# MLP chunks in pairs: scaling, maxima, silu and left-tap addition over two chunks at once

### What is the reference?

```python
x = x + tanh(g_xattn) * attention(layernorm(x), ctx)     # 16 heads of 64, 512 tokens, width 512
x = x + tanh(g_ffn) * ffn(layernorm(x))

def ffn(x):                                    # x [512 tokens, 512]
    h = bit_linear(x, w1)                      # 2048 hidden
    h = depthwise_conv1d(h.T, conv_w, conv_b).T   # 3 taps along the tokens, per hidden channel
    return bit_linear(silu(h), w2)

def bit_linear(x, w):                          # forward values
    s = 127 / max(max(abs(x), axis=-1), 1e-5)  # one scale per token: the maximum over all channels
    xq = clip(round(x * s), -128, 127) / s
    r = 1 / max(mean(abs(w)), 1e-5)
    wq = clip(round(w * r), -1, 1) / r
    return xq @ wq.T
```

### What does the change do?

Scaling, silu, left-tap addition and maxima are issued once for two chunks, over two neighbouring banks or tiles. Hidden chunks have three slots of two banks (banks 4 and 5, 6 and 7, 2 and 3), and turned chunks have one slot of two banks (0 and 1). The tap products on ScalarE and the right taps on VectorE stay one chunk each. The orders of the four engines are stated in pairs: the maxima follow the scaling by three pairs, silu follows the tap products by two, and the transposes follow the matmuls by four. Six tiles instead of three hold convolution results.

```diff
--- before.py
+++ after.py
@@ -145,8 +145,9 @@
 
 
 
-UP_BANKS, MAX_BANKS, CONV_BUFS = 4, 4, 3
-TURN_LATER, MAX_LATER, SILU_LATER, TAP_LATER = 5, 5, 2, 1
+PAIRS, SLOTS = FC // 2, (4, 6, 2)
+CONV_BUFS = 2 * len(SLOTS)
+TURN_LATER, MAX_LATER, SILU_LATER = 4, 3, 2
 LAST_CHUNKS = 4
 DVE_ROUNDS = 2
 
@@ -201,8 +202,7 @@
         turned = banks[:, 4:6].rearrange("p q (c k) -> p q c k", c=TC)
         proj, head_out = banks[:, 6], banks[:, 7]
         token_acc = [banks[:, b] for b in (6, 0, 1, 2)]
-        up_acc, misc, up_spread_acc = banks[:, 4:4 + UP_BANKS], banks[:, 7], banks[:, 3]
-        max_acc = [banks[:, b] for b in range(MAX_BANKS)]
+        misc, up_spread_acc, max_acc = banks[:, 7], banks[:, 3], banks[:, 0:2]
 
 
         x_sb = sb("x_sb", [P, TC, D], F32)
@@ -248,7 +248,7 @@
             xn, xq = sb("xn", [P, TC, D], F32, mlp), sb("xq", [P, TC, D], BF16, mlp)
             xqT = sb("xqT", [P, DC, S], BF16, mlp)
             up_scale = sb("up_scale", [P, S], F32, mlp)
-            chunk_max = sb("chunk_max", [P, TC, FC], F32, mlp)
+            chunk_max = sb("chunk_max", [P, FC, TC], F32, mlp)
 
         consts_in, ident16_in_sb, half_set, ones_set, bias_scaled, gates_done = (
             sem(n) for n in ("consts_in", "ident16_in_sb", "half_set", "ones_set", "bias_scaled", "gates_done"))
@@ -339,7 +339,16 @@
 
         def hidden(f):
 
-            return up_acc[:, f % UP_BANKS]
+            return banks[:, SLOTS[f // 2 % len(SLOTS)] + f % 2]
+
+        def hidden_pair(p):
+
+            at = SLOTS[p % len(SLOTS)]
+            return banks[:, at:at + 2]
+
+        def conv_pair(p):
+            at = 2 * p % CONV_BUFS
+            return slice(at, at + 2)
 
         OUT_AT = FC - TC
         w1q_flat = w1q[:].rearrange("p c f -> p (c f)")
@@ -482,10 +491,13 @@
                 if t < TC - 1:
                     scale_w2(W2_SCALES[t + 1])
 
-            for f in range(FC - 1):
-                pool.wait_ge(right_added, f + 1)
-                tile, left = conv[:, f % CONV_BUFS, 1:S], left_tap[:, f % CONV_BUFS, 1:S]
+            for p in range(PAIRS - 1):
+                pool.wait_ge(right_added, 2 * p + 2)
+                tile, left = conv[:, conv_pair(p), 1:S], left_tap[:, conv_pair(p), 1:S]
                 pool.tensor_tensor(tile, tile, left, ALU.add).then_inc(conv_done, 1)
+            pool.wait_ge(right_added, FC - 1)
+            tile, left = conv[:, (FC - 2) % CONV_BUFS, 1:S], left_tap[:, (FC - 2) % CONV_BUFS, 1:S]
+            pool.tensor_tensor(tile, tile, left, ALU.add).then_inc(conv_done, 1)
             for f in range(DVE_ROUNDS, FC):
                 pool.wait_ge(act_scaled, f + 1)
                 pool.tensor_scalar(act_out[:, f], act_out[:, f], 1.0, ROUND, ALU.mult, ALU.add).then_inc(act_rounded, 1)
@@ -694,29 +706,30 @@
 
             def tap_products(f):
 
-                act.wait_ge(hidden_done, f + 1)
+                p = f // 2
+                act.wait_ge(hidden_done, p + 1)
                 if f < FC - 1:
-                    wait(act, conv_done, f + 1 - CONV_BUFS)
+                    wait(act, conv_done, p + 1 - len(SLOTS))
                     act.activation(left_tap[:, f % CONV_BUFS, 1:S], hidden(f)[:, 0:S - 1], ACT.Copy, scale=taps[:, f, 0:1])
-                wait(act, act_done, f + 1 - CONV_BUFS)
+                wait(act, act_done, p + 1 - len(SLOTS))
                 act.activation(conv[:, f % CONV_BUFS], hidden(f), ACT.Identity, bias=conv_bias[:, f:f + 1], scale=taps[:, f, 1:2]).then_inc(products_done, 1)
 
-            def silu(f):
-                if f < FC - 1:
-                    act.wait_ge(conv_done, f + 1)
-                else:
+            def silu_pair(p):
+                act.wait_ge(conv_done, p + 1)
+                if p == PAIRS - 1:
                     act.wait_ge(last_conv_done, 1)
 
-                if f < FC // 2:
-                    act.wait_ge(w2_ready, f + 1)
-                act.activation(act_out[:, f], conv[:, f % CONV_BUFS], ACT.Silu).then_inc(act_done, 1)
-
-            for f in range(FC):
-                tap_products(f)
-                if f >= SILU_LATER:
-                    silu(f - SILU_LATER)
-            for f in range(FC - SILU_LATER, FC):
-                silu(f)
+                if p < PAIRS // 2:
+                    act.wait_ge(w2_ready, 2 * p + 2)
+                act.activation(act_out[:, 2 * p:2 * p + 2], conv[:, conv_pair(p)], ACT.Silu).then_inc(act_done, 1)
+
+            for p in range(PAIRS):
+                tap_products(2 * p)
+                tap_products(2 * p + 1)
+                if p >= SILU_LATER:
+                    silu_pair(p - SILU_LATER)
+            for p in range(PAIRS - SILU_LATER, PAIRS):
+                silu_pair(p)
             for f in range(DVE_ROUNDS, FC):
                 act.wait_ge(act_rounded, f + 1 - DVE_ROUNDS)
                 act.activation(act_q[:, f], act_out[:, f], ACT.Copy, bias=-ROUND).then_inc(act_q_done, 1)
@@ -945,11 +958,12 @@
                 add_attention(t)
                 token_step(t)
 
-            def scale_hidden(f):
-                dve.wait_ge(up_done, f + 1)
-                if f == 0:
+            def scale_pair(p):
+                dve.wait_ge(up_done, p + 1)
+                if p == 0:
                     dve.wait_ge(up_scale_done, 1)
-                dve.tensor_tensor(hidden(f), hidden(f), up_scale[:], ALU.mult).then_inc(hidden_done, 1)
+                both = up_scale[:].rearrange("p (a s) -> p a s", a=1).to_broadcast([P, 2, S])
+                dve.tensor_tensor(hidden_pair(p), hidden_pair(p), both, ALU.mult).then_inc(hidden_done, 1)
 
             def add_right(f):
                 dve.wait_ge(products_done, f + 1)
@@ -960,24 +974,25 @@
                     dve.wait_ge(right_added, FC)
                     dve.scalar_tensor_tensor(tile[:, 1:S], hidden(f)[:, 0:S - 1], taps[:, f, 0:1], tile[:, 1:S], ALU.mult, ALU.add).then_inc(last_conv_done, 1)
 
-            def largest(f):
-
-                dve.wait_ge(max_turned, f + 1)
-                dve.tensor_reduce(chunk_max[:, :, f], max_acc[f % MAX_BANKS].rearrange("p (t k) -> p t k", t=TC), AX_X, ALU.max,
+            def largest(p):
+
+                dve.wait_ge(max_turned, p + 1)
+                dve.tensor_reduce(chunk_max[:, 2 * p:2 * p + 2], max_acc.rearrange("p a (t k) -> p a t k", t=TC), AX_X, ALU.max,
                                   apply_absolute_value=True).then_inc(max_read, 1)
 
-            for f in range(FC):
-                scale_hidden(f)
-                if f >= MAX_LATER:
-                    largest(f - MAX_LATER)
-                if f >= TAP_LATER:
-                    add_right(f - TAP_LATER)
-            for f in range(FC - TAP_LATER, FC):
-                add_right(f)
-            for f in range(FC - MAX_LATER, FC):
-                largest(f)
-            dve.wait_ge(max_read, FC)
-            chain.then(dve.tensor_reduce(down_max[:], chunk_max[:], AX_X, ALU.max))
+            for p in range(PAIRS):
+                scale_pair(p)
+                if p >= 1:
+                    add_right(2 * p - 2)
+                    add_right(2 * p - 1)
+                if p >= MAX_LATER:
+                    largest(p - MAX_LATER)
+            add_right(FC - 2)
+            add_right(FC - 1)
+            for p in range(PAIRS - MAX_LATER, PAIRS):
+                largest(p)
+            dve.wait_ge(max_read, PAIRS)
+            chain.then(dve.tensor_reduce(down_max[:], chunk_max[:].rearrange("p f t -> p t f"), AX_X, ALU.max))
             chain.then(dve.tensor_scalar(down_step[:], down_max[:], QUANT_EPS, 1 / 127, ALU.max, ALU.mult))
             dve.reciprocal(down_inv[:], down_step[:]).then_inc(down_inv_done, 1)
             dve.wait_ge(down_gain_done, 1)
@@ -1199,28 +1214,30 @@
                 pe.matmul(banks[:, 5, 0:P], ones[:], ones[:], start=True, stop=True)
             turn_tokens(3)
             pe.wait_ge(xqT_done, TC)
-            def turn_chunk(f):
-
-                pe.wait_ge(act_done, f + 1)
-                if f == 0:
-
-                    pe.wait_ge(up_scale_done, 1)
-                wait(pe, max_read, f - MAX_BANKS + 1)
-                for t in range(TC):
-                    mm = pe.transpose(max_acc[f % MAX_BANKS][:, t * P:(t + 1) * P], act_out[:, f, t * P:(t + 1) * P], ident)
+            def turn_pair(p):
+
+                pe.wait_ge(act_done, p + 1)
+                wait(pe, max_read, p)
+                for a in range(2):
+                    for t in range(TC):
+                        mm = pe.transpose(max_acc[:, a, t * P:(t + 1) * P], act_out[:, 2 * p + a, t * P:(t + 1) * P], ident)
                 mm.then_inc(max_turned, 1)
 
             pe.wait_ge(w1_even, W1_PIECES // 2)
             pe.wait_ge(w1_odd, W1_PIECES // 2)
-            for f in range(FC):
-                wait(pe, right_added, f + 1 - UP_BANKS)
-                for c in range(DC):
-                    mm = pe.matmul(hidden(f), w1q[:, c, f * P:(f + 1) * P], xqT[:, c], start=(c == 0), stop=(c == DC - 1))
```

(16 more changed lines are left out.)

### What does the profiler show before the change?

How to read it: one execution, slowest core, us unless ns; L and a number is a source line. 1 busy time by engine, 2 the same in 40 slices (tenths; PEclk the granted TensorE clock), 3 DMA queues, 4 the chain that set the end, 5 groups by cost and what they waited for, 6 DMA issues and landing times.

```text
span 275.9 us, 4199 instructions; the slowest of 8 cores (270.7 to 275.9 us)
## 1 busy us (share of the span) xinstructions
PE 243.7 (88%) x1378; PEld 184.2 (67%) x1378; DVE 204.4 (74%) x350; ACT 197.8 (72%) x407; POOL 147.7 (54%) x176
## 2 busy tenths in 40 slices
PE   8299998999999999999999896785999788956895
PEld 8278786797798788787887774564887634424342
DVE  0782688889899879797979876265566389997944
ACT  1263688978979778789788974487467599991560
POOL 0394407737249368469768255179433057661650
PEclk9869999999999999999999999797999999995599
DMA  6995244656518423322431009018000000000003
GB/s 146 296 286 132 76 153 125 205 170 192 189 40 305 135 97 114 115 83 90 149 104 38 0 2 362 18 38 328 19 1 0 2 0 0 0 0 2 0 0 152
DMA packets 14069, 28.73 MB, mean 104 GB/s; under 512 B 1632, under 2 KB 1760, under 8 KB 13536
## 3 DMA queue, kind: packets, MB, share of 16 engines
q1 hardware_dynamic: 14048, 28.47, 31.9%
HBM read 27.41 MB, written 1.05 MB: 103 GB/s over the span
## 4 chain that ended last, share of the span: by engine, by line
PE 57%; DVE 22%; ACT 9%; issue 4%; DMA 3%; POOL 2%; SPq 0%; ACTq 0%; DVEq 0%
PE banks L1030 12%; PE banks L1115 8%; PE banks L1074 6%; PE banks L1023 6%; PE banks L1083 6%; PE banks L1229 6%; PE banks L1097 4%; PE banks L1098 4%; DMA ct_raw<-in_ctx_t 3%; DVE conv L957 3%; DVE ptL L800 3%; DVE banks L952 3%; ACT probs L548 3%; DVE chunk_max L966 3%; PE banks L1048 2%
## 5 line engine op out<-in xcount | busy, mean ns | idle before, releaser
L445 POOL TENSOR_SCALAR probs<-probs,inv_sum 128x512 f32<-128x512 f32 x64 | 43.9, 698 | 65.1 <-DVE inv_sum L795 65.1
L548 ACT ACTIVATE probs<-banks,neg_max 128x512 f32<-128x512 f32 x64 | 43.7, 695 | 6.9 <-DVE neg_max L790 6.7
L556 ACT CAST ptH<-banks 128x512 fp32r<-128x512 f32 x64 | 34.6, 591 | 18.9 <-PE banks L1083 10.9
L800 DVE TENSOR_TENSOR ptL<-banks,ptH 128x512 fp32r<-128x512 f32 x64 | 41.0, 682 | 9.3 <-ACT ptH L556 8.7
L790 DVE TENSOR_REDUCE neg_max<-banks 128x2 f32<-128x1024 f32 x32 | 38.6, 1215 | 3.1 <-PE banks L1074 3.1
L1083 PE MATMUL banks<-consts,probs 128*128 128x128 f32 x256 | 34.1, 274 | 4.1 <-DVE ptL L800 4.1
L1083 PEld LDWEIGHTS banks<-consts,probs 128*128 128x128 f32 x256 | 29.1, 140 | 10.3 <-issue 5.6
L1097 PE MATMUL banks<-ptH,vHL 128*128 128x512 f32 x64 | 26.9, 420 | 1.5 <-DVE context L808 1.3
L488 POOL TENSOR_TENSOR conv<-conv,left_tap 128x511 f32<-128x511 f32 x15 | 19.0, 1269 | 15.7 <-DVE conv L957 15.7
L1098 PE MATMUL banks<-ptL,vHL 128*128 128x512 f32 x64 | 26.0, 406 | 0.0
L1115 PE MATMUL banks<-acts,cH 128*128 128x512 f32 x64 | 22.0, 417 | 3.1 <-DVE acts L882 3.1
(11 more groups left out here) (130 smaller groups left out, 583.2 us busy)
## 6 DMA issues: line engine op xcount, KB each, us to landing
prep<-in_w SPq DMA_DIRECT2D x48, 256.0 KB, 3.0
stage<-in_wk SPq DMA_DIRECT2D x8, 256.0 KB, 4.1
stage<-in_wq SPq DMA_DIRECT2D x8, 256.0 KB, 4.0
stage<-in_wv SPq DMA_DIRECT2D x8, 256.0 KB, 3.6
stage<-in_wo SPq DMA_DIRECT2D x8, 256.0 KB, 4.3
act_out<-in_w SPq DMA_DIRECT2D x2, 1024.0 KB, 7.2
act_q<-in_w SPq DMA_DIRECT2D x2, 1024.0 KB, 7.4
x_sb<-in_x SPq DMA_DIRECT2D x2, 512.0 KB, 6.6
```

The lines of the kernel that those rows point to most:

```text
L445: pool.tensor_scalar(tile, tile, inv_sum[:, u % 2, q:q + 1], 1.0, ALU.mult, ALU.mult).then_inc(probs_done, 1)
L548: act.activation(probs[:, u % 2, q], scores[:, u % 2, q], ACT.Exp, bias=neg_max[:, u % 2, q:q + 1], accum_out=row_sum[:, u % 2, q:q + 1]). ...
L556: act.copy(pt_tile(ptH, u, q), turned[:, q]).then_inc(pt_high, 1)
L800: dve.tensor_tensor(pt_tile(ptL, u, q), turned[:, q], pt_tile(ptH, u, q).bitcast(F32), ALU.subtract).then_inc(pt_low, 1)
```

### How long did it take before?

| What | Value |
| --- | --- |
| Time, median of 3 runs | 278.11 us (277.69 to 279.06) |
| The profiled execution's own time | 277.7 us |
| Span of the slowest core in it (core 5) | 275.9 us |
| Spans of all cores | 270.7 to 275.9 us |
| TensorE busy | 243.7 us (88%) |
| VectorE busy | 204.4 us (74%) |
| ScalarE busy | 197.8 us (72%) |
| GpSimd busy | 147.7 us (54%) |
| Up projection starts | 219.24 us from the start of the span |
| Down projection starts | 256.09 us |

### Did it help?

Slower: a run takes 1.8% more time than it did.

The kernel with chunks in pairs takes 283.0 us (median of 6 runs, 282.36 to 283.47) against 278.13 us (277.28 to 279.06, 6 runs): a ratio of 1.0182, with a 95% interval of 1.0147 to 1.0217. It is slower by 4.9 us. In some executions some of the cores run at a lower clock and the kernel takes 5% or more longer; the times of kernels here are of executions without that, as their median where there are several.

A forecast was written before the change was run, and what follows sets the result against it. VectorE was taken to set the pace where the change acts. Filling 2 us, minus 1.2 saved, plus 3.6 at the end made 4.4 us more, taken as 3.9 for the clock: 282.0 us, range 279.2 to 285.6.

The forecast's parts named there:

- VectorE sets the pace, and a pair saves little: Where the change acts: VectorE bounds at 3.7 us a pair; two-bank instructions save 0.05 to 0.1 us each, about 1.2 us.
- Filling the stage costs something: Start of the hidden stage: first scaling waits for eight matmuls instead of four; 2 us lost, shorter instructions give back 1.2.
- The end of the stage is the main cause: End of the hidden stage: turning and maximum of pairs alternate in one slot, 8.4 us instead of 4.8, 3.6 more.
- The clock: Turns at the stage's end: at full clock each a microsecond shorter, so 3.9 us taken instead of 4.4.
- The strongest way to the other side: Hidden stage: silu and maxima keep ahead, end overlaps as before, only saved fixed costs count, 277.3 us; chance of faster 0.07.

### Why was the prediction right, and where a size was off?

The direction, the mechanism and the range held: 282.0 us was forecast, within 279.2 to 285.6, and 283.0 us measured, against 278.1 before. The main cause is that the turned chunks have one slot of two banks at the end of the hidden stage, where the eight transposes of a pair and its maximum have to alternate. With a second slot there, and nothing else changed, the kernel took 278.9 us.

That the total came within 1.0 us is in part luck, as misses in both directions partly cancelled. The hidden stage grew by 5.4 to 5.7 us where the forecast had 4.4, cut to 3.9 for the clock; the filling cost less than forecast and the end more; and the stretch after the stage gave back 0.9 us on the slowest cores, which the forecast had not counted. Each point by itself:

- **VectorE sets the pace, and a pair saves little.** It was said that a VectorE pair of chunks costs 3.7 us and that two-bank instructions save 0.05 to 0.1 us each, 1.2 us in all. Measured: 3.57 instead of 3.70 us a pair. Scaling went from 2 x 0.60 to 1.14 us and the maximum from 2 x 0.59 to 1.13, 0.05 to 0.06 us each, at the low end of what was forecast: sixteen of them make about 0.9 us. The forecast's rows compared unlike lengths: 1.18 us is from the start of one maximum to the start of the third, 1.215 us from the start of one instruction to its own end. A single maximum takes 0.68 us to its end and 0.59 to the next start, so 0.09 had to come off, which gives 0.055. The Trainium skill (Vector Engine (DVE) Microarchitecture Reference, section 5.2, Measured stream behaviour on trn2) puts the fixed cost of a VectorE instruction at about 75 ns after overlap; this case's trace has 0.05 to 0.06 us for an instruction saved, near it and somewhat lower.
- **Filling the stage costs something.** Forecast: 2 us, less the 1.2 that shorter instructions give back. The last of the taps (the second one of chunk 15) ends 30.95 us after the copy of the tokens before and 32.04 after on the slowest cores, so 1.1 us net where 0.8 was forecast. But 0.76 us of this is no filling: it is VectorE's wait for the turn of pair 4, which ran at the half clock. On cores 0, 2 and 4 that turn ran at the full clock, and the last tap ended 31.2 us after the copy, only 0.25 later than before. With the eight times 0.13 us that the shorter instructions gave back, filling cost about 1.3 us there, less than the 2 forecast. The wait moved to the end instead: from the last tap to the final reduction these cores took 8.5 us, the slowest core 8.0, and before it was 3.4. With the scaling alone back to single chunks the first maximum came 1.4 us earlier in the stage, and the stage took 38.0 to 38.2 instead of 39.7 to 40.0 us.
- **The end of the stage is the main cause.** The forecast was that turning and maximum of pairs alternate in one slot, and that the end grows from 4.8 to 8.4 us. That is the mechanism that the runs show: with turned pairs 5 and 7 in two other banks, and all pairing kept, the kernel took 278.9 us, 1.0045 times before instead of 1.0182; and with nothing but the maxima of the kernel before taken in pairs from one slot of two banks, it took 281.9 us, 1.0169 times before. In that last kernel the hidden stage grew by 4.1 to 4.5 us on five cores; on the other three it grew by 5.7 to 5.8, since their clock also fell early in the stage.
- **The term that was mis-sized is this end.** From the end of the tap of chunk 14 to the final reduction it took 9.4 us, not 8.4 (250.2 to 259.6). The last two alternations were about right in size, 6.6 us (252.99 to 259.57) against 6.4 forecast, but about 2 us were set for all that comes ahead of them. It was 2.8 us: two more taps on VectorE (250.2 to 251.6), the maximum of pair 5 (1.24) and 0.14 to the next turn. The single rows of before, 0.67, 0.67 and about 1.2 us, already add up to 2.5. The forecast also let the alternation begin with pair 5. It began with pair 4: its turn came 2.5 us after TensorE's work before, its maximum waited 0.76 us for it, and pair 5 was turned only when that maximum was taken, at 249.65, to end at 251.60, just when the last tap did.
- **The clock.** The rows of before had 0.50 (1.2 GHz) for this stretch, and the forecast nevertheless took half a microsecond off, in case that it was full. It was at half for the last three turns on every core and for the turn of pair 4 on five of eight. With 10 and then 6 small matmuls into an unused bank (fillers) in the gaps ahead of each turn it stayed at full, turn to turn fell from 3.34 to 2.48 us, and the kernel took 279.8 us (1.008 times before), still with one slot. So slot and clock carry the loss together: the alternation leaves gaps of 1.4 us in TensorE's work, the clock is at half throughout this stretch, and the turns that everything waits for take 1.96 us instead of 1.1. The Trainium skill (TensorE: Matmul & The Clock Gate, Part 1) gives two states of the array's clock, 1.2 GHz when idle and 2.4 GHz when busy; the granted clocks of 0.50 and 1.00 here agree.
- **The strongest way to the other side** was that maxima keep ahead and the end overlaps, at 277.3 us. (With the 1.2 us that the shorter instructions were said to save it would be 276.9.) It did not come about, and even with the second slot the kernel stayed 0.45% above before. By the stage's length that rest is filling, since second slot and single scaling together bring it to 34.8 us against 34.3; for the whole time of the kernel this stays open, with a single execution of that kernel at 279.2 us, no lower than the 278.9 of the second slot alone.
- **Not forecast** was that the down projection gives something back: on the slowest cores the stretch from the final reduction to the end took 19.7 instead of 20.6 us. Over the cores it is 20.2 to 20.9 us before, and after 19.5 to 19.8 on seven cores and 20.9 on one. With it goes the time for which the clock stays at half once the down projection has begun: about 5 us on core 5 before and 3 us on core 1 after, but nearly 6 us on core 2 after, the one with 20.9. No run here changed this by itself, so the cause is not shown.

### What carries over to other kernels?

Merging two instructions over two banks buys only the fixed part of one, here 0.05 to 0.06 us, and it doubles the grain at which buffers are handed over. Before merging, count the slots on both sides of each hand-over: single banks let one engine write while the other reads, one slot of two banks does not, and the price comes where the queue runs dry, at the end of the stage, once for every pair still outstanding. If banks fall free by then, use them as the second slot: here that took back three quarters of the loss (from 1.82% to 0.45%), with a few lines.

### What did the runs show of the hardware that was not expected?

- The clock can fall in the middle of the stage. In the kernel of before with one slot for the maxima, TensorE sat idle for 2.3 us ahead of a turn; on cores 3, 5 and 7 the clock then fell, on the other five, with the same program, it did not. The rows are the stretches from 228 to 232 us, first of core 1 and then of core 5:

```profile
228.00:232.00 4.00, 2.05 (x14) 1.51 (x15) 4.00 (x7) 4.00 (x8) 2.73 (x3) 1.00 0.00 0
```

```profile
228.00:232.00 4.00, 3.21 (x11) 2.15 (x12) 2.93 (x5) 3.95 (x7) 2.78 (x3) 0.57 0.00 0
```

  The hidden stage took 38.8 us on core 1 and 40.1 us on core 5. Of two cores with the same gaps one paid 1.3 us more.
- Matmuls that are there only to fill a gap are easy to misjudge: 20 recorded matmuls of 128 columns in float32 (ten in the program) took 2.23 us at the full clock, and 12 (six) took 1.34. Filling more than the wait puts the fillers themselves into the chain and gives up all that the clock brings: 282.5 us with 18 ahead of the first late turn and 10 ahead of the others, 279.8 us with 10 and 6.
- The same gap does not bring the same clock. In the kernel after, TensorE was idle for 2.48 us ahead of the turn of pair 4 on all eight cores. On five of them (1, 3, 5, 6 and 7) the eight transposes then took 1.97 us, on three (0, 2 and 4) 1.09. The rows are of core 1 and of core 0:

```profile
246.27 1.97 PE L1223 MATMUL banks<-consts,act_out 128*128 128x128 f32 x8 [2.48 <-ACT act_out L724]
```

```profile
242.10 1.09 PE L1223 MATMUL banks<-consts,act_out 128*128 128x128 f32 x8 [2.48 <-ACT act_out L724]
```
